# Sorting each token's two expert entries by expert index instead of by weight, with 70 tiles a list instead of 71

## The chip, the cores and the metric

The kernel runs on one core of one Trainium2 chip. The metric is the device time of one execution in microseconds (us), the median of several runs. Engines are named as the profile names them: PE (TensorE matmul), PEld (its weight loads), DVE (VectorE), ACT (ScalarE), POOL (GpSimd), SP (SyncE, which here only issues DMAs).

## What is computed

For 8 batches of 1024 tokens of width 128: a graph attention layer over an adjacency mask with a residual and a norm, and then a mixture of 8 experts in which each token takes the two experts with the largest gate logits. Cut to what matters here:

```python
x = x + gnn(layernorm(x), adj, ...)                 # 4 heads, 1024 x 1024 masked scores
y = layernorm(x)
top_w, top_i = jax.lax.top_k(y @ Wg + bg, 2)        # two experts of each token
top_w = softmax(top_w)
for e in range(8):
    h = gelu(y @ W1[e] + b1[e])                     # 128 -> 512
    out += w_dense[:, e:e + 1] * (h @ W2[e] + b2[e])  # weight is 0 unless e is one of the two
return x + out
```

The sum over a token's two experts does not depend on which of the two is called the first.

## The kernel before

The kernel has two phases.

**Attention phase** (`attention_phase`). A loop of nine bodies, b = 0 to 8, each of 16 units, s = 0 to 15. A unit computes the scores of one block of 128 keys against 512 queries for four heads (PE, L415), clips and masks them (DVE `clip`, L637, two of 128x1024 a unit), exponentiates them (ACT, L500), multiplies by the values (PE `context`, L425) and sums the denominators (PE `denominators`, L434, copied by ACT at L512). Eight units later the transposed result (PE L452) is scaled (DVE `scale`, L659) and added up (POOL `accumulate`, L923). Once in four units PE transposes the denominators (L443) into the same PSUM bank from which L659 reads, so L443 waits for the L659 ahead of it (semaphore `scaled`), and DVE inverts them (L644). What follows for a finished batch (output projection, norms, gate, routing) is woven into the units of the next two bodies, each step at a unit written out by hand in the functions `body` of every engine. All order is fixed in the program: each engine runs its instructions in the order written and waits on semaphores.

**Routing** of batch b - 2 is done in body b by DVE. At s = 2 `choose` takes the two expert indices of each token (`topi`, cast to `topf`), and makes `hot`, a 0/1 table of 8 columns for the first entry and 8 for the second. PE counts ranks from it (`ranks`, L397 and L399), and DVE makes the row at which each entry goes (`take_ranks` L751, `slots` L756 to L760). At s = 6 `entries` makes the two softmax weights out of `egap`, the exponential of the difference of the two logits: the first is 1/(1 + egap), the second egap/(1 + egap). POOL then scatters the rows of the batch into DRAM (`sort_rows`, L1005, one indirect DMA for each of 8 tiles and each of the 2 lists). List 0 holds every token's entry with the larger weight and list 1 the other, each list grouped by expert. POOL also does the second norm's multiply and add (L934, L936) at s = 6. The last batch is routed after the loop, with nothing beside it: `choose`, `entries`, `take_ranks`, `slots`, and then a table of which expert and which DRAM tile each tile of the two lists has (`expert_of`, `list_tile`, L841 to L869). Body 8 has no scores of its own and does the rest of batch 7.

**Expert phase** (`expert_phase`). A loop over NT = 2 * TP tiles of 128 entries, the TP tiles of list 0 and then those of list 1. TP is 71: 8192 tokens are 64 tiles, and the eight experts' last tiles may each be partly full, which can add seven. A tile costs one transpose (L1120), an up projection (L1128) and a down projection (L1138) on PE; the weights are picked by the expert's number. SP loads the rows (L1069), DVE mixes (L1195, L1200), POOL scatters the result (L1102): list 0 into a scratch in the order of list 1, list 1 into the output. SP starts list 1's loads of that scratch (L1074) once all of list 0 has been scattered. Tiles past the real ones are blank rows whose scatter indices lie out of bounds; they are computed all the same.

The constant that the change touches, and the two functions that do:

```python
TP = B * N // P + EX - 1          # L42, 71
NT = 2 * TP                       # L43, 142
```

## Time and profile before

| | us |
|---|---|
| median of 3 runs (lowest, highest) | 961.42 (960.54, 962.41) |
| the profiled execution | 960.51 |
| its span, first to last instruction | 958.4 |
| attention bodies with scores (b = 0 to 7), end about | 590 |
| body 8 and routing of the last batch, up to the first expert matmul | 590 to 668 |
| list 0's tiles | 668 to 813 |
| turn from list 0 to list 1 | 813 to 817 |
| list 1's tiles | 817 to 950 |

The profile's page gives busy time by engine and in 40 slices; a timeline lists single instructions as start, duration, engine, line, operation, tiles, and in square brackets how long the engine was idle before and what ended that. The chain of waits is the work that ended last, followed back. Busy time of PE is modelled.

### The profile page before, as it was taken

What the parts mean: (1) busy time and instruction counts of PE and PEld (TensorE: products, weight loads), DVE (VectorE), ACT (ScalarE), POOL (GpSimd) and SP (SyncE); (2) the same over time, 40 slices, a digit from 0 to 9 for tenths busy, and PEclk for the clock granted to TensorE, in tenths of its full rate; (3) what the DMA queues carried; (4) which work ended last, traced back from release to release, by engine and by line L of the source; (5) the groups of instructions that cost most, each with busy time, mean ns of one, the idle gap of its engine ahead of it and who ended that gap; (6) DMA issues with size and microseconds to landing.
All of it is one profiled execution on the core that took longest, in us unless ns stands there. A gap on an engine that the chain in (4) does not pass through costs nothing. (4 is left out here: it accounts for less than half of the span.)

```text
span 958.4 us, 22623 instructions
## 1 busy us (share of the span) xinstructions
PE 843.1 (88%) x6326; PEld 564.2 (59%) x6326; DVE 724.5 (76%) x1901; ACT 635.3 (66%) x1298; POOL 604.9 (63%) x613
## 2 busy tenths in 40 slices
PE   4599999999999999999999999320999999899996
PEld 1245444544445444445445444220999999899996
DVE  4878888888888888888987997424667776566764
ACT  4497879779779779779779667020656565456653
POOL 4415547478788678788778677675555554455554
PEclk9799999999999999999999999555999999899999
DMA  9574234134234234244134103514554332333340
GB/s 286 141 161 97 62 71 109 43 101 124 64 104 121 65 102 121 66 107 120 40 105 127 35 31 95 176 54 117 132 129 112 108 104 69 106 103 107 95 114 25
DMA packets 94166, 97.06 MB, mean 101 GB/s; under 512 B 18751, under 2 KB 69578, under 8 KB 94048
## 3 DMA queue, kind: packets, MB, share of 16 engines
q1 hardware_dynamic: 82000, 70.63, 29.6%
q0 software_dynamic: 10176, 22.18, 7.1%
q10 hardware_dynamic: 1872, 2.82, 0.9%
q8 instruction: 56, 0.92, 0.4%
q14 instruction: 62, 0.51, 0.2%
HBM read 40.90 MB, written 25.98 MB: 70 GB/s over the span
## 5 line engine op out<-in xcount | busy, mean ns | idle before, releaser
L637 DVE SCALAR_TENSOR_TENSOR probs<-ps_s,cap 128x1024 f32<-128x1024 f32 x256 | 304.9, 1211 | 29.0 <-PE ps_s L415 28.4
L500 ACT ACTIVATE probs<-probs 128x1024 f32<-128x1024 f32 x256 | 258.2, 1052 | 16.6 <-DVE probs L637 15.7
L1168 ACT ACTIVATE hidT<-ps_h,b_now 128x128 f32<-128x128 f32 x568 | 162.0, 368 | 114.3 <-PE ps_h L1128 79.0
L923 POOL TENSOR_TENSOR ctx_n<-ctx_n,prod 128x512 f32<-128x512 f32 x112 | 144.2, 1287 | 78.2 <-DVE prod L659 77.6
L415 PE MATMUL ps_s<-q_stack,k_stack 128*128 128x512 f32 x512 | 158.5, 431 | 11.1 <-DMA k_stack<-ctx_n 5.9
L1128 PE MATMUL ps_h<-xT,w_now 128*128 128x128 f32 x1136 | 153.2, 279 | 4.2 <-DVE xT L1187 4.2
L1138 PE MATMUL ps_y<-probs,hidT 128*128 x1136 | 152.0, 277 | 0.1
L434 PE MATMUL ps_d<-probs,place 128*32 128x512 f32 x1024 | 133.8, 594 | 16.0 <-ACT den_sb L512 15.9
L1128 PEld LDWEIGHTS ps_h<-xT,w_now 128*128 128x128 f32 x1136 | 141.2, 196 | 4.4 <-DVE xT L1187 4.4
L506 ACT ACTIVATE ctx_sb<-ps_c 128x512 f32<-128x512 f32 x128 | 75.8, 592 | 101.1 <-PE ps_c L425 98.3
L1138 PEld LDWEIGHTS ps_y<-probs,hidT 128*128 128x128 f32 x1136 | 139.5, 194 | 0.6 <-issue 0.6
L425 PE MATMUL ps_c<-probs,v_sb 128*32 128x512 f32 x1024 | 137.3, 608 | 0.0
L1176 DVE COPY w_now<-probs 128x512 f32 x142 | 63.5, 447 | 74.6 <-issue 73.1
L1102 POOL DMA_INDIRECT out<-rows x71 | 77.1, 1086 | 63.6 <-issue 35.3
L1102 POOL DMA_INDIRECT mid_scratch<-rows x71 | 71.1, 1001 | 65.1 <-DVE rows L1200 56.6
L452 PEld LDWEIGHTS ps_t<-ident,ctx_sb 128*128 128x128 f32 x512 | 56.5, 143 | 92.6 <-ACT ctx_sb L506 57.0
L415 PEld LDWEIGHTS ps_s<-q_stack,k_stack 128*128 128x128 f32 x512 | 88.6, 192 | 34.3 <-issue 14.2
L659 DVE TENSOR_TENSOR prod<-ps_t,recip 128x512 f32<-128x512 f32 x112 | 76.3, 681 | 29.2 <-issue 23.9
L434 PEld LDWEIGHTS ps_d<-probs,place 128*32 128x32 f32 x1024 | 31.2, 110 | 99.9 <-issue 63.5
L452 PE MATMUL ps_t<-ident,ctx_sb 128*128 128x128 f32 x512 | 84.4, 289 | 3.5 <-DVE prod L659 3.5
L1005 POOL DMA_INDIRECT sorted_scratch<-xy,slot x64 | 63.5, 993 | 25.0 <-issue 19.8
L1005 POOL DMA_INDIRECT sorted_scratch<-xy,slot_sb x64 | 64.0, 1000 | 16.9 <-issue 15.2
(144 smaller groups left out, 1034.0 us busy)
## 6 DMA issues: line engine op xcount, KB each, us to landing
q_stack<-part SPq DMA_DIRECT2D x256, 64.0 KB
k_stack<-part SPq DMA_DIRECT2D x224, 64.0 KB
rows<-sorted_scratch SPq DMA_DIRECT2D x71, 129.0 KB, 2.2
rows<-sorted_scratch SPq DMA_DIRECT2D x71, 65.0 KB, 1.9
rows<-mid_scratch SPq DMA_DIRECT2D x71, 64.0 KB
x_res<-x_dram SPq DMA_DIRECT2D x8, 512.0 KB
x_in<-x_dram SPq DMA_DIRECT2D x7, 512.0 KB, 4.1
probs<-adjT_dram ACTq DMA_DIRECT2D x4, 512.0 KB, 7.2
```

The costliest lines, as they stand in the source:

```text
L415: last = pe.matmul(ps_s[hp][:, n, :], k_stack[par][:, h, j * P:(j + 1) * P], q_stack[par][:, h, half * NQ:(half + 1) * NQ], start=True, st ...
L425: last = pe.matmul(ps_c[DH * h:DH * (h + 1), :], v_sb[par][:, j, DH * h:DH * (h + 1)], probs[:, u % RING, h, :], start=True, stop=True, ti ...
L434: last = pe.matmul(ps_d[DH * h:DH * (h + 1), :], place[:, g_, :], probs[:, u % RING, h, :], start=(g_ == 0), stop=(g_ == GROUP - 1), tile_ ...
L452: last = pe.transpose(ps_t[:, t * P:(t + 1) * P], ctx_sb[:, u % CRING, t * P:(t + 1) * P], ident[:, :])
L500: act.activation(buf, buf, ACT.Exp).then_inc(probs_ready, 1)
L637: dve.scalar_tensor_tensor(out=probs[:, u % RING, 2 * hp:2 * hp + 2, :], in0=ps_s[hp][:, :, :], scalar=-CLIP, in1=c, op0=ALU.max, op1=ALU. ...
L923: pool.tensor_tensor(dst, dst, prod[:, u % 2, :, :], ALU.add).then_inc(summed, 1)
L1005: return pool.indirect_dma_start(out=sorted_dram[k][:, :], out_offset=bass.IndirectOffsetOnAxis(ap=slot[:, t, k:k + 1], axis=0), in_=rows[ ...
L1102: pool.indirect_dma_start(out=dst[:, :], out_offset=bass.IndirectOffsetOnAxis(ap=place[k][:, r, :], axis=0), in_=x2[:, r, :], in_offset=No ...
L1128: last = pe.matmul(ps_h[n % 2][m // 2][:, m % 2 * P:m % 2 * P + P], w1_now[:, n % 2, m * P:(m + 1) * P], xT[:, n % 2, :], start=True, stop ...
L1138: last = pe.matmul(ps_y[n % 2][:, 0:D], hidT[:, n % 2, m, :], w2[:, bass.ds(e, 1), m, :], start=(m == 0), stop=(m == HB - 1))
L1168: act.activation(hidT[:, n % 2, m, :], ps_h[n % 2][m // 2][:, m % 2 * P:m % 2 * P + P], ACT.Gelu, bias=b1_now[:, n % 4, m:m + 1]).then_inc ...
```

## The change

List 0 gets each token's entry with the lower expert index, list 1 the one with the higher index. List 0 then never holds expert 7 and list 1 never holds expert 0, so that seven experts share a list and it has at most 64 + 6 = 70 tiles.

- `TP` goes from 71 to 70, `NT` from 142 to 140. The tables of L852 to L869 get one column fewer a list.
- `choose` gets four DVE instructions of 128x8 ahead of `hot`: the smaller and the larger of the two indices (`expert_f`), and for each list whether its entry is the one of larger weight (`low_is`, 1 or 0). `hot` is made from `expert_f`, after a wait for them.
- `entries` gets three more DVE instructions: `part_w` is max(egap, low_is) for each list (1 for the larger weight's entry, since egap is at most 1, and else egap), 1/(1 + egap) is made in a tile of its own, and both weights are a product of the two.

```diff
-TP = B * N // P + EX - 1
+TP = B * N // P + EX - 2
...
-        topf = sb("topf", [P, T, 2])
+        topf, expert_f = sb("topf", [P, T, 2]), sb("expert_f", [P, T, 2])
+        low_is = [sb(f"low_is{k}", [P, T]) for k in range(2)]
+        part_w, weight_w = [sb(f"part_w{k}", [P, T]) for k in range(2)], sb("weight_w", [P, T])
...
                 if b >= 1:
                     dve.wait_ge(slots_ready, b)
+                for k, lower_or_higher in enumerate((ALU.min, ALU.max)):
+                    ins = dve.tensor_tensor(expert_f[:, :, k], topf[:, :, 0], topf[:, :, 1], lower_or_higher)
+                for k, order in enumerate((ALU.is_lt, ALU.is_gt)):
+                    ins = dve.tensor_tensor(low_is[k][:, :], topf[:, :, 0], topf[:, :, 1], order)
+                step(ins)
                 for k in range(2):
                     ins = dve.tensor_tensor(hot[:, 0:T, k * EX:(k + 1) * EX],
                                             iota_e[:, :].unsqueeze(1).to_broadcast([P, T, EX]),
-                                            topf[:, :, k:k + 1].to_broadcast([P, T, EX]), ALU.is_equal)
+                                            expert_f[:, :, k:k + 1].to_broadcast([P, T, EX]), ALU.is_equal)
...
                 dve.wait_ge(egap_ready, b + 1)
-                step(dve.tensor_scalar(second_w, egap[:, :], 1.0, None, ALU.add))
-                step(dve.reciprocal(first_w, second_w))
-                dve.tensor_tensor(second_w, egap[:, :], first_w, ALU.mult)
+                for k in range(2):
+                    dve.tensor_tensor(part_w[k][:, :], egap[:, :], low_is[k][:, :], ALU.max)
+                step(dve.tensor_scalar(weight_w[:, :], egap[:, :], 1.0, None, ALU.add))
+                step(dve.reciprocal(weight_w[:, :], weight_w[:, :]))
+                dve.tensor_tensor(first_w, part_w[0][:, :], weight_w[:, :], ALU.mult)
+                dve.tensor_tensor(second_w, part_w[1][:, :], weight_w[:, :], ALU.mult)
```

On DVE in body 2, units 2 and 3, there stood before (`prod` is what `scale` writes, `probs` what `clip` writes; in brackets the semaphores waited for):

```order
L724 TENSOR_TENSOR gap<-top 128x8 [waits dve_step]
L725 CAST topf<-topi 128x16
L729 TENSOR_TENSOR hot<-iota_e,topf 128x8x8 [waits dve_step]
L729 TENSOR_TENSOR hot<-iota_e,topf 128x8x8
L659 TENSOR_TENSOR prod<-ps_t,recip 128x512 [waits summed,ctxT_ready,recip_ready]
```

and now, at the same place on DVE:

```order
L726 TENSOR_TENSOR gap<-top 128x8 [waits dve_step]
L727 CAST topf<-topi 128x16
L731 TENSOR_TENSOR expert_f<-topf 128x8 [waits dve_step]
L731 TENSOR_TENSOR expert_f<-topf 128x8
L733 TENSOR_TENSOR low_is<-topf 128x8 x2
L736 TENSOR_TENSOR hot<-iota_e,expert_f 128x8x8 [waits dve_step]
L736 TENSOR_TENSOR hot<-iota_e,expert_f 128x8x8
L661 TENSOR_TENSOR prod<-ps_t,recip 128x512 [waits summed,ctxT_ready,recip_ready]
```

Four instructions and a wait stand ahead of `hot`, and so ahead of the `scale` for which PE's L443 waits.

On DVE at the turn from unit 6 to unit 7 of body 2, before:

```order
L738 TENSOR_SCALAR xy<-egap 128x8 [waits egap_ready]
L739 RECIPROCAL xy<-xy 128x8 [waits dve_step]
L740 TENSOR_TENSOR xy<-egap,xy 128x8 [waits dve_step]
L741 COPY xy<-token_no 128x8
L659 TENSOR_TENSOR prod<-ps_t,recip 128x512 [waits summed,ctxT_ready,recip_ready]
```

and now, on DVE:

```order
L746 TENSOR_TENSOR part_w<-egap,low_is 128x8 [waits egap_ready]
L746 TENSOR_TENSOR part_w<-egap,low_is 128x8
L747 TENSOR_SCALAR weight_w<-egap 128x8
L748 RECIPROCAL weight_w<-weight_w 128x8 [waits dve_step]
L749 TENSOR_TENSOR xy<-part_w,weight_w 128x8 [waits dve_step]
L750 TENSOR_TENSOR xy<-part_w,weight_w 128x8
L751 COPY xy<-token_no 128x8
L661 TENSOR_TENSOR prod<-ps_t,recip 128x512 [waits summed,ctxT_ready,recip_ready]
```

Two instructions come ahead of the old first one and one more behind the reciprocal; the `scale` of unit 7 stands behind them all. The same two places exist in every body from 2 to 8 and once after the loop.

## Rows read from the trace of the kernel before

**Rows 1.** The page: PE's busy share in 40 slices, in tenths.
```profile
PE   4599999999999999999999999320999999899996
```
**Rows 2.** Busy time by stretch: length; PE, PEld, DVE, ACT, POOL; clock; DMA share, GB/s.
```profile
395.00:470.00 75.00, 72.31 (x526) 37.03 (x522) 66.58 (x149) 61.06 (x95) 58.96 (x59) 1.00 0.35 92
...
707.00:812.00 105.00, 104.35 (x935) 104.09 (x934) 74.83 (x273) 62.42 (x221) 54.47 (x55) 1.00 0.39 105
```
**Rows 3.** The chain of waits, in order of time: start, us, what.
```profile
721.43 0.89 PE ps_y L1138 x8
...
806.74 0.89 PE ps_y L1138 x8
...
824.80 0.89 PE ps_y L1138 x8
...
946.35 0.89 PE ps_y L1138 x8
```
**Rows 4.** Timeline of body 4, units 2 and 3 (DVE and PE).
```profile
319.54 0.17 DVE L724 TENSOR_TENSOR gap<-top 128x8 f32<-128x8 f32 x1
319.63 0.17 DVE L725 CAST topf<-topi 128x16 f32<-128x16 uint32 x1
...
319.83 0.36 DVE L729 TENSOR_TENSOR hot<-iota_e,topf 128x64 bf16<-128x64 f32 x2
320.11 0.69 DVE L659 TENSOR_TENSOR prod<-ps_t,recip 128x512 f32<-128x512 f32 x1
...
321.33 1.23 DVE L637 SCALAR_TENSOR_TENSOR probs<-ps_s,cap 128x1024 f32<-128x1024 f32 x1 [0.54 <-PE ps_s L415]
...
321.60 0.60 PE L443 MATMUL ps_t<-ident,den_sb 128*128 128x128 f32 x4
```
**Rows 5.** Timelines of body 5 and of body 7, the same units.
```profile
393.11 0.68 DVE L659 TENSOR_TENSOR prod<-ps_t,recip 128x512 f32<-128x512 f32 x1
...
394.26 0.60 PE L443 MATMUL ps_t<-ident,den_sb 128*128 128x128 f32 x4
...
536.41 0.63 PE L443 MATMUL ps_t<-ident,den_sb 128*128 128x128 f32 x4 [0.20 <-DVE prod L659]
```
**Rows 6.** Timeline of body 4, units 6 and 7 (POOL, DVE, PE).
```profile
337.11 1.09 POOL L934 TENSOR_TENSOR xy<-xy,gamma 128x512 f32<-128x512 f32 x1
...
337.99 0.25 DVE L738 TENSOR_SCALAR xy<-egap 128x8 f32<-128x8 f32 x1
...
338.28 1.09 POOL L936 TENSOR_TENSOR xy<-xy,x_res 128x512 f32<-128x512 f32 x1
338.51 0.90 DVE L740 TENSOR_TENSOR xy<-egap,xy 128x8 f32<-128x8 f32 x1
...
339.40 0.68 DVE L659 TENSOR_TENSOR prod<-ps_t,recip 128x512 f32<-128x512 f32 x1
...
340.38 0.60 PE L443 MATMUL ps_t<-ident,den_sb 128*128 128x128 f32 x4
```
**Rows 7.** Timeline of body 7, units 6 and 7.
```profile
552.82 0.68 DVE L659 TENSOR_TENSOR prod<-ps_t,recip 128x512 f32<-128x512 f32 x1
...
553.64 0.63 PE L443 MATMUL ps_t<-ident,den_sb 128*128 128x128 f32 x4 [0.53 <-DVE prod L659]
```
**Rows 8.** Timeline of body 8: a POOL instruction that met a DVE one.
```profile
611.16 0.39 POOL L886 TENSOR_SCALAR rs_g<-mv_g 128x4 f32<-128x4 f32 x1
611.19 0.28 DVE L756 TENSOR_TENSOR pos<-pos,hot 128x128 f32<-128x128 f32 x1
```
**Rows 9.** Timeline of body 4 behind unit 7: where DVE waits for PE again.
```profile
344.44 0.69 DVE L659 TENSOR_TENSOR ctx_n<-ps_t,recip 128x512 f32<-128x512 f32 x1 [1.55 <-PE ps_t L452]
```
**Rows 10.** Timeline of the last batch's routing.
```profile
647.10 0.36 DVE L729 TENSOR_TENSOR hot<-iota_e,topf 128x64 bf16<-128x64 f32 x2
...
648.40 0.29 DVE L751 TENSOR_TENSOR pos<-ps_x,fill 128x128 f32<-128x128 f32 x1 [0.32 <-PE ps_x L399]
...
651.16 0.75 DVE L852 TENSOR_TENSOR xn<-v_sb,full 128x568 f32<-128x568 f32 x1
```

## The prediction

> **What bounds the kernel now.** I read the page's slices first [rows 1]: PE is at nine tenths in both phases, with a gap between them (slices 28 to 30) in which the last batch is routed. So there are three stages with three limits. In the expert phase the stretch of 707 to 812 us has PE busy for 104.35 of 105 us at full clock, and DVE for 74.83 [rows 2]: there a tile costs what PE takes for it. The chain of waits gives the price [rows 3]: in list 0, from the down projection at 721.43 to the one at 806.74 there are 45 tiles, 85.31 / 45 = 1.896 us; in list 1, from 824.80 to 946.35 there are 64, 121.55 / 64 = 1.899 us. In the attention phase (395 to 470 us) PE is busy for 72.31 of 75 us, DVE for 66.58 and ACT for 61.06 [rows 2]: PE sets the pace, but DVE has only 8 us a body to spare, and they are not where I would need them. In the gap everything is one chain of short instructions, mostly DVE's.
>
> The change takes tiles out of the first kind of stage and puts short DVE instructions into the other two. The sum is made against the profiled execution, 960.51 us, of which 958.4 is the span and 2.1 lies around it; the median of 961.42 lies 0.91 above it and I add that at the end.
>
> **Two tiles fewer.** Every tile is computed, blank or not, so 71 to 70 in each list is 1.896 + 1.899 = **-3.80 us**, all on the path. Routing the reference's own inputs on paper: before 68 and 66 of the 71 tiles hold tokens, after it 66 and 67 of 70 do. So both lists still end in blank tiles (3 and 5 before, 4 and 3 after), and neither the turn between the lists nor the end of the kernel meets another kind of tile than before; I take both as unchanged.
>
> **The four instructions and the wait in `choose`.** Back-to-back instructions of this size start 0.09 us apart (L724 at 319.54, L725 at 319.63) though each is shown as 0.17 long, and a wait for the previous one costs the rest: L725 to L729 is 0.20 [rows 4]. Four more starts at 0.09 less the last, and 0.20 for it with its wait: 3 x 0.09 + 0.20 = 0.47 us, by which `hot` and the `scale` behind it (L659) move.
> In bodies 2, 3, 4 and 6 this is hidden. In body 4 L659 ends at 320.80, and PE takes up L443 at 321.60 because it is busy until then. From an end of L659 to the start of an L443 that waits for it there is 0.14 (body 7: 553.50 to 553.64 [rows 7]). So the slack is 321.60 - 320.94 = 0.66, more than 0.47, and the clip after it (L637) was idle for 0.54 waiting for PE [rows 4]. In body 5 L659 ran later, ended at 393.79, and the slack is 394.26 - 393.93 = 0.33 [rows 5]: 0.14 us comes out. In body 7, which has no next batch to prepare, PE already waits 0.20 for this L659 [rows 5]: all 0.47 comes out. After the loop `hot` is on the chain: PE's ranks wait for it, DVE waits 0.32 for the ranks (L751, [rows 10]), and everything up to the first expert tile follows. All 0.47 comes out again; the three extra instructions of `entries` there take 3 x 0.09 = 0.27 and fit into that 0.32. Together 0.14 + 0.47 + 0.47 = **+1.08 us**. In body 8 DVE then waits for other things for several us (PE is at two or three tenths there [rows 1]), so nothing is counted.
>
> **The three instructions in `entries`.** This is the uncertain part. Taken alone they are 0.27 us, but here they stand beside POOL. In body 4 L740, 8 elements a lane, took 0.90 instead of 0.17: it started at 338.51 and ended at 339.41, just behind the end of POOL's L936 (339.37); L738, started at 337.99, ended at 338.24, just behind the end of L934 (338.20) [rows 6]. So a DVE instruction that reads two SBUF tiles, or is a plain SBUF copy of this kind, waits for a POOL instruction that is under way. Who wins when both want to start: L886 on POOL started at 611.16, DVE's L756 at 611.19; L756 took its usual 0.28 and L886 0.39, ending 0.08 behind L756 [rows 8]. So DVE wins if it starts up to 0.03 us behind POOL.
> The new order in body 4: the first max starts at 337.99 and ends like L738 at 338.24, the second starts at 338.16, the addition at 338.25. L936 starts at 338.28, so both are ahead of it and it is held for about 0.05. The reciprocal did not wait for POOL before and does not now. The first product waits for L936 as L740 did and ends at about 339.46; behind it stands one more product: L659 starts 0.09 + 0.05 = 0.14 us later than at 339.40. Its slack towards L443 is 340.38 - (340.08 + 0.14) = 0.16 [rows 6]. So in bodies 2 to 6, which look alike, nothing comes out; in body 7, where L443 already waits 0.53 for L659 [rows 7], 0.14 does. I add 0.1 for body 8, where POOL itself is on the chain and may be held for a moment: **+0.24 us**.
>
> The Trainium skill, "SBUF — State Buffer", section "SBUF: two separate sides", states it as a lock on a pair of ports shared by DVE and GpSimd: a DVE instruction with two SBUF inputs, or in a two-port mode, and a GpSimd instruction exclude each other, and whichever starts first holds the pair for its whole length. The rows agree with the excluding; with starts taken by the clock L756 should have waited for L886, and did not. Taken strictly for the addition at 338.25 against L936 at 338.28, it gives the same winner by 0.03 us only.
>
> **The table.** L852 takes 0.75 us for 568 elements [rows 10]; eight instructions of that size lose 8 elements each, 8 x 0.75 x 8 / 568 = **-0.08 us**.
>
> **Sum.** -3.80 + 1.08 + 0.24 - 0.08 = **-2.56 us**: the profiled execution to 957.95, the median to 961.42 - 2.56 = **958.9**.
>
> **Does a stall of PE stay lost?** I count them in full. Behind unit 7 DVE waits 1.55 us for PE's L452 [rows 9], so DVE is in step with PE again before it could catch up on its account; PE has no idle time of its own to give.
>
> **Rivals.**
> 1. *POOL wins the race in `entries`* (L936 gets in ahead of the addition). For: the margin is 0.03 us of start times, and I have one row for who wins. Then the addition ends at 339.41, and behind it come 0.03 for the wait, 0.21 + 0.03 for the reciprocal, two products and the copy at 0.09 each less the overlap: L659 starts at about 339.93, 0.53 later. Less the slack of 0.16 that is 0.37 in each of the bodies 2 to 6, 1.85, and 0.53 in body 7: 2.4 instead of 0.14. Net -0.3 us: 961.1, no change. This is where the section cited above would lead if POOL's request counts first. Chance 0.30.
> 2. *Everything in the bodies is hidden or made up for later.* DVE is idle for 8 of 75 us [rows 2], and PE's waits might just move. Then only the 0.47 after the loop counts: -3.80 + 0.47 - 0.08 = -3.4: 958.0. Against: rows 9. Chance 0.13.
> 3. *Slower: `choose` is held up by POOL too.* If POOL's work at s = 2 holds the four new instructions as L936 held L740, by up to 0.73 us (0.90 - 0.17), the shift there is 0.47 + 0.73 = 1.20, and 1.20 - 0.66 = 0.54 comes out in each of bodies 2, 3, 4 and 6, 0.87 in body 5 and 1.20 in body 7, 4.2 us; with rival 1's 2.4 and the rest of the sum, -3.80 + 4.2 + 2.4 + 0.47 + 0.1 - 0.08 = +3.3: 964.7. It decides from 3.9 us of loss in all. Against: L724 and L725 and `hot` took their plain times at 319.54 to 320.19 in body 4 [rows 4]. Chance 0.07.
> 4. *The change doesn't do what it says*, that is, the time of a tile or the turn between lists moves with the new lists. One scatter that lands later at the turn would cost about a tile, 1.9 us, net -0.7: 960.7. Chance 0.05.
>
> **Numbers.** The forecast has 0.45. A measurement of this kernel tells from no change what is above about 0.2%, 1.9 us. The forecast lies 0.6 beyond that: I give it four in five to count as faster, 0.36; rival 2 adds 0.13, the others 0.02: **faster 0.51**. **Slower 0.06** is nearly all rival 3. The rest, **0.43**, is the same. The range from **957.3** to **962.0** takes in rival 2 with 0.7 of scatter below, rivals 1 and 4 with 0.9 above, and leaves out rival 3.
>
> **What would show it.** Tile distance still 1.90 us and 140 tiles. In `entries` of bodies 2 to 7: L936 at its usual 1.09 or a little over, and the addition (L747) short; if instead L747 or the second max lasts about 1.0, rival 1 holds. L443 at s = 7 of bodies 2 to 6 without a wait (forecast) or with one of about 0.4. At s = 3: no wait in bodies 2, 3, 4, 6, about 0.67 in body 7. After the loop, `hot` 0.47 later with the same 0.3 wait for the ranks. Wrong it would be if a body grew by more than 0.5 us, or if the last batch's routing grew by more than 0.7.

## The result, and the profile after

| | before | after |
|---|---|---|
| median (lowest to highest), 10 runs each | 961.94 (958.01 to 963.76) | 956.05 (955.16 to 959.17) |
| the profiled execution | 960.51 | 955.73 |
| ratio, with its 95% interval | | 0.9949 [0.9937, 0.9962] |

The changed kernel is 4.9 us faster by the ratio (3.7 to 6.1). That is below the range of the forecast, 957.3, and the forecast gain of 2.56 us lies outside the interval: the direction was right, the size was not. A second set of runs gave 0.9948 (f2_after below). Single executions of one kernel lie 2 to 8 us apart, so that every figure for a whole kernel comes from several runs, and a profile shows the place of an effect better than its mean size.

In the code after, lines are shifted: L434, L443, L512, L637 and L659 are now L436, L445, L514, L639 and L661, L936 is L946, L1128 and L1138 are L1138 and L1148, and L1102, L1195 and L1200 are L1112, L1205 and L1210.

The page after, PE's busy share and granted clock in 40 slices, answers to [rows 1]; the gap between the phases is in slices 28 to 30 as before:

```profile
PE   4599999999999999999999989330999999899996
...
PEclk8699999999999999999999999655899999999999
```

Busy time by stretch (length; PE, PEld, DVE, ACT, POOL; clock; DMA share, GB/s), for [rows 2]:

```profile
395.00:470.00 75.00, 72.32 (x530) 36.95 (x522) 67.22 (x156) 62.10 (x98) 59.18 (x58) 1.00 0.35 93
700.00:805.00 105.00, 104.19 (x932) 103.84 (x932) 74.92 (x275) 62.70 (x220) 54.40 (x55) 1.00 0.40 107
```

DVE has 0.64 us more to do in these 75 us of the attention phase, and PE is as busy as it was.

The chain of waits after (start, us, what), for [rows 3]:

```profile
711.43 0.89 PE ps_y L1148 x8
...
804.48 0.89 PE ps_y L1148 x8
...
819.76 0.91 PE ps_y L1148 x8
...
940.01 0.89 PE ps_y L1148 x8
```

In list 0 these are 49 tiles, 93.05 / 49 = 1.899 us each; in list 1 63 tiles, 120.25 / 63 = 1.909. So one tile costs what it did (1.896 and 1.899), within 0.01. List 1's 0.01 does not belong to the change: between its down projections at 824.41 and 936.55, f2_after, the same kernel, has 112.14 / 59 = 1.901.

The timeline of body 4, units 2 and 3 (start, us, engine, line, operation, tiles), for [rows 4]:

```profile
319.95 0.17 DVE L727 CAST topf<-topi 128x16 f32<-128x16 uint32 x1
...
320.15 0.24 DVE L731 TENSOR_TENSOR expert_f<-topf 128x8 f32<-128x8 f32 x2
320.31 0.24 DVE L733 TENSOR_TENSOR low_is<-topf 128x8 f32<-128x8 f32 x2
320.58 0.36 DVE L736 TENSOR_TENSOR hot<-iota_e,expert_f 128x64 bf16<-128x64 f32 x2
...
320.86 0.68 DVE L661 TENSOR_TENSOR prod<-ps_t,recip 128x512 f32<-128x512 f32 x1
...
321.93 0.60 PE L445 MATMUL ps_t<-ident,den_sb 128*128 128x128 f32 x4
```

From the cast to `hot` there are now 0.63 us, where there were 0.20: 0.43 for four instructions and a wait (0.47 forecast). L661 ends at 321.54, and PE takes up L445 at 321.93 without a wait: hidden, as forecast.

The same body, units 6 and 7, for [rows 6]. This is the race between DVE and POOL:

```profile
336.92 0.32 DVE L746 TENSOR_TENSOR part_w<-egap,low_is 128x8 f32<-128x8 f32 x2
...
337.17 0.16 DVE L747 TENSOR_SCALAR weight_w<-egap 128x8 f32<-128x8 f32 x1
337.22 1.09 POOL L946 TENSOR_TENSOR xy<-xy,x_res 128x512 f32<-128x512 f32 x1
337.36 0.20 DVE L748 RECIPROCAL weight_w<-weight_w 128x8 f32<-128x8 f32 x1
...
337.60 0.75 DVE L749 TENSOR_TENSOR xy<-part_w,weight_w 128x8 f32<-128x8 f32 x1
...
338.41 0.68 DVE L661 TENSOR_TENSOR prod<-ps_t,recip 128x512 f32<-128x512 f32 x1
...
339.31 0.60 PE L445 MATMUL ps_t<-ident,den_sb 128*128 128x128 f32 x4
```

DVE's addition (L747) starts 0.05 us ahead of POOL's L946 and takes its plain 0.16. The first product (L749) waits until L946 ends, as L740 did before. PE does not wait at L445.

Body 7, where the same two places had no slack, for [rows 5, 7]:

```profile
535.38 0.63 PE L445 MATMUL ps_t<-ident,den_sb 128*128 128x128 f32 x4 [0.63 <-DVE prod L661]
...
552.69 0.63 PE L445 MATMUL ps_t<-ident,den_sb 128*128 128x128 f32 x4 [0.59 <-DVE prod L661]
```

The first wait was 0.20 and was forecast at 0.67; the second was 0.53, forecast 0.67.

The last batch's routing, for [rows 10]:

```profile
646.73 0.36 DVE L736 TENSOR_TENSOR hot<-iota_e,expert_f 128x64 bf16<-128x64 f32 x2
...
648.03 0.29 DVE L761 TENSOR_TENSOR pos<-ps_x,fill 128x128 f32<-128x128 f32 x1
...
650.79 0.74 DVE L862 TENSOR_TENSOR xn<-v_sb,full 128x560 f32<-128x560 f32 x1
```

The cast is at 646.09. `hot` follows it 0.64 us later, and L761 follows `hot` by 1.30, as L751 did (647.10 to 648.40): the three instructions of `entries` went into the 0.32 in which DVE had waited for the ranks.

**Where the 4.7 us between the spans of the two profiled executions lie** (segments between fixed points of the two timelines): up to the cast of body 2 +0.36; bodies 2 to 6 -1.82; body 7 +0.51; body 8 +0.14; routing to the first expert tile +0.56; first tiles -0.27; the rest of list 0 -1.74; the turn, on PE from list 0's last down projection to the fifth of list 1, -0.88; the rest of list 1 -1.30; the end -0.26. The two tiles are in it as -1.74 and -1.30, since at the distances above the remaining tiles took up to 0.01 us longer. Three pieces are in no term of the forecast: the turn, the bodies, and the end, which came out alike in every profile: 9.3 us from PE's last down projection to the last instruction with 71 tiles, 9.1 with 70. Of the bodies' 1.82, most was one wait of 1.62 us in body 4 for a scatter's landing, which another execution of the same kernel before (e4_before) does not have. Against that one the bodies gain 356.61 - 356.16 = 0.45. This 0.45 holds up over the other profiles: with the old code nine of twelve have 356.56 to 356.70 us and the other three, with such a wait of 1.6 to 1.8 us, 358.0 to 358.1; with the code of the change six of seven have 356.14 to 356.27 and one 356.43 (f3_two_more, below, left out).

### The profile page after: what moved, and what is told of

It is laid out like the page before. It is cut to its first block and busy times, and to the rows that moved or that the text cites. A ratio compares the mean times of both kernels' runs of the same rounds, so it can differ in the third digit from the quotient of the medians.

```text
span 953.7 us, 22535 instructions
## 1 busy us (share of the span) xinstructions
PE 839.4 (88%) x6292; PEld 559.5 (59%) x6292; DVE 726.7 (76%) x1947; ACT 633.7 (66%) x1290; POOL 603.3 (63%) x611
## 5 line engine op out<-in xcount | busy, mean ns | idle before, releaser
L639 DVE SCALAR_TENSOR_TENSOR probs<-ps_s,cap 128x1024 f32<-128x1024 f32 x256 | 305.1, 1213 | 27.7 <-PE ps_s L417 25.6
L1138 PE MATMUL ps_h<-xT,w_now 128*128 128x128 f32 x1120 | 150.2, 278 | 3.8 <-DVE xT L1197 3.8
L1148 PE MATMUL ps_y<-probs,hidT 128*128 x1120 | 149.6, 277 | 0.5 <-ACT hidT L1178 0.4
L436 PE MATMUL ps_d<-probs,place 128*32 128x512 f32 x1024 | 134.4, 597 | 15.9 <-ACT den_sb L514 15.7
L1138 PEld LDWEIGHTS ps_h<-xT,w_now 128*128 128x128 f32 x1120 | 138.4, 195 | 4.0 <-DVE xT L1197 4.0
L1148 PEld LDWEIGHTS ps_y<-probs,hidT 128*128 128x128 f32 x1120 | 136.8, 193 | 1.5 <-issue 0.9
L1112 POOL DMA_INDIRECT out<-rows x70 | 76.0, 1086 | 62.5 <-issue 31.9
L1112 POOL DMA_INDIRECT mid_scratch<-rows x70 | 69.8, 997 | 64.5 <-DVE rows L1210 56.5
L661 DVE TENSOR_TENSOR prod<-ps_t,recip 128x512 f32<-128x512 f32 x112 | 76.2, 680 | 28.3 <-issue 23.0
L436 PEld LDWEIGHTS ps_d<-probs,place 128*32 128x32 f32 x1024 | 31.2, 110 | 99.8 <-issue 63.6
```

Source lines behind the costliest of these rows:

```text
L436: last = pe.matmul(ps_d[DH * h:DH * (h + 1), :], place[:, g_, :], probs[:, u % RING, h, :], start=(g_ == 0), stop=(g_ == GROUP - 1), tile_ ...
L639: dve.scalar_tensor_tensor(out=probs[:, u % RING, 2 * hp:2 * hp + 2, :], in0=ps_s[hp][:, :, :], scalar=-CLIP, in1=c, op0=ALU.max, op1=ALU. ...
L1112: pool.indirect_dma_start(out=dst[:, :], out_offset=bass.IndirectOffsetOnAxis(ap=place[k][:, r, :], axis=0), in_=x2[:, r, :], in_offset=No ...
L1138: last = pe.matmul(ps_h[n % 2][m // 2][:, m % 2 * P:m % 2 * P + P], w1_now[:, n % 2, m * P:(m + 1) * P], xT[:, n % 2, :], start=True, stop ...
L1148: last = pe.matmul(ps_y[n % 2][:, 0:D], hidT[:, n % 2, m, :], w2[:, bass.ds(e, 1), m, :], start=(m == 0), stop=(m == HB - 1))
```

## The experiments

I held four theories against each other. **A**: a tile costs 1.9 us wherever it is, and the instructions what the forecast says. **B**: 71 tiles a list are themselves too dear, for something at the turn. **C**, its mechanism: a load of PE's instructions falls into the turn with 71 tiles and delays the landing of list 0's last scatter. **D**: the added instructions or the new lists have a price or a gain of their own. The texts of e1 to e4, written first, use letters of their own: their "my theory" is A with the instructions' price, their rival A is D's new lists, their rival B is B, and their rival C says that the instructions cost nothing.

Times below are medians, with the number of runs; a difference is the ratio to the kernel before, measured beside it, times 961.

### The parts alone

**e1_tiles**: only the constant.

```diff
-TP = B * N // P + EX - 1
+TP = B * N // P + EX - 2
```

> Old lists (by weight) and old DVE code, but 70 tiles a list instead of 71; the reference's inputs fill 68 and 66, so nothing is cut off. My theory (the change gains what two tiles take, 3.8 us, pays about 1 us on DVE, and the rest of the measured 4.9 us is something else): -3.8 us, ratio 0.9960. Rival A (the measured gain beyond 2.6 us comes from the new lists, whose scatters land sooner): -3.8 us here too. Rival B (a list one tile shorter also shortens the turn between the lists or the end): -5 to -6 us, ratio 0.9945.

Measured: 954.47 (7 runs), 0.993 [0.9907, 0.9953]: -6.7 us, where A says -3.8 and even the interval (-8.9 to -4.5) leaves that out.

**e2_ops**: the added instructions with 71 tiles, with operands by which the lists stay as they were.

```diff
-dve.tensor_tensor(expert_f[:, :, k], topf[:, :, 0], topf[:, :, 1], lower_or_higher)
+dve.tensor_tensor(expert_f[:, :, k], topf[:, :, k], topf[:, :, k], lower_or_higher)
-for k, order in enumerate((ALU.is_lt, ALU.is_gt)):
-    ins = dve.tensor_tensor(low_is[k][:, :], topf[:, :, 0], topf[:, :, 1], order)
+for k, order in enumerate((ALU.is_equal, ALU.is_gt)):
+    ins = dve.tensor_tensor(low_is[k][:, :], topf[:, :, 0], topf[:, :, 0], order)
```

> Old lists, 71 tiles, but all seven added DVE instructions and the wait, fed with operands that give the old order (the smaller and larger of an index and itself, 1 and 0 for low_is). My theory: +1.0 to +1.3 us, ratio 1.0012: PE's wait at L443 in body 7, unit 3, grows by 0.4 to 0.5, hot comes 0.45 later after the loop, bodies 2 to 6 do not grow. Rival A: the same. Rival C (the added instructions cost nothing over ten runs, or even help by moving others out of step): 0 or below, ratio 1.000 or less.

Measured: 961.91 (12 runs), 1.0012 [0.9997, 1.0028]: +1.2 us (-0.3 to +2.7).

**e3_lists**: the whole change, but with 71 tiles.

> The whole change but 71 tiles a list. My theory: like the run with the instructions alone, +1.0 to +1.3 us. Rival A (the new lists' scatters land sooner): 1 to 2 us less than that run, so -0.9 to +0.2 us, and no wait of L704 in body 4 for the scatter. Rival B: +1.0 to +1.3 us.

Measured: 963.95 (12 runs), 1.0027 [1.0011, 1.0043]: +2.6 us. From here to the whole change, again two tiles, it is 961 x (1.0027 - 0.9948) = 7.6 us.

**e4_before**: the kernel before once more, to see how far two measurements of one kernel lie apart.

> The kernel before once more, for a second profile and for the width of the comparison. Ratio 1.000 by all. If the wait for the scatter at L702 in body 4 (1.62 us in the first profile) is there again, it belongs to the kernel (rival A); if it is gone or in another body, it is scatter of single executions (my theory).

Measured: 962.02 (12 runs), 1.0014 [0.9997, 1.0031]. So a difference of 1 to 1.5 us between two medians means nothing, and e2 is not told from zero. The wait of 1.62 us in body 4 is gone, as expected if it is scatter of single executions. The instructions did two things that can be seen in the traces. PE's waits in body 7 grew as in the changed kernel. And a wait in body 6 got shorter. In e4_before PE waits at the denominators

```profile
479.39 1.06 PE L434 MATMUL ps_d<-probs,place 128*32 128x512 f32 x8 [1.38 <-ACT den_sb L512]
```

and in the changed kernel at the same place

```profile
478.50 1.06 PE L436 MATMUL ps_d<-probs,place 128*32 128x512 f32 x8 [1.18 <-ACT den_sb L514]
```

From the cast of body 6 to that of body 7 it is 71.56 us in e4_before and 71.23 after (71.24 in e2_ops). I had not expected a gain from more instructions, and why that wait gets shorter is not settled.

### How the time goes with the number of tiles

**f1_tiles73**: old lists and code, 73 tiles. **f2_after**: the changed kernel again, beside it.

> Old lists and code with 73 tiles a list, 4 tiles more in all, every added one blank. If a tile costs what PE takes for it (1.90 us) and the run with 70 tiles had luck: +7.6 us, ratio 1.0079. If a tile costs more than its matmuls in an execution as it is timed (the run with 70 gave -6.7 us for 2 tiles, 3.3 each): +13 us, ratio 1.014. If 70 tiles is special (where the tables and rows lie, which slot of the ring of 12 the second list begins in): +7.6 us here, and again -6 for 70 tiles.

> The changed kernel once more. By my theory (-3.8 us for the tiles, +0.6 to +1.1 for the instructions) it lies 2.6 to 3.2 us below the kernel before, ratio 0.997; by the rival (two tiles fewer give 6 us or more) 5 us, ratio 0.995, as first measured.

Measured: f1 967.0 (6 runs), 1.0063 [1.0044, 1.0082], +6.1 us (4.2 to 7.9); f2 956.07 (6 runs), 0.9948 [0.9928, 0.9968].

**g1_tiles72** and **g2_tiles70_again**: the same with 72 and with 70 tiles.

> Old lists and old routing code, 72 tiles a list in place of 71, so two more blank tiles in all. Theory A (a tile costs 1.9 us wherever it stands): +3.8 us over the kernel before, 965.3. Theory B (with 71 tiles a list the time is itself about 2 to 3 us too high, for a reason at the turn between the lists, where the last scatter of list 0 landed in 2.3 to 4.1 us with 71 tiles and in 2.3 to 2.5 with 70 or 73): only +1 to +2 us, 962.5 to 963.5, and the landing at the turn near 2.4.

> Old lists and old routing code, 70 tiles a list: the same kernel as e1_tiles, for a second pair of numbers. Theory A: -3.8 us, 957.7. Theory B: -6 to -7 us, 954.7 to 955.7, as in e1_tiles.

Measured: g1 963.93 (12 runs), 1.0024 [1.0011, 1.0038]; g2 954.26 (6 runs), 0.9924 [0.9905, 0.9942]. Together, against 71 tiles:

| tiles a list | by 1.9 us a tile | measured |
|---|---|---|
| 70 | -3.8 | -6.7, -7.3 |
| 72 | +3.8 | +2.3 |
| 73 | +7.6 | +6.1 |

From 70 to 73, six tiles, it is 13.1 us by the middle of the 70s, where six tiles cost 11.4. At 1.9 us a tile, 72 and 73 lie on one line, 71 lies 1.5 us above it and 70 some 1.7 below it, and each point has a width of 1.3 to 2.2 us to either side. So the step from 71 to 70 is the one that is too large, and the times don't say whether 71 is too dear or 70 too cheap. The same step with the added instructions or the whole change in both kernels gives -7.2 (e2_ops to g3_ops_70, below) and -7.6 (e3_lists to f2_after). B is supported as a surplus at this step. Its text for 72 tiles also expected a landing near 2.4 us at the turn. That missed: the scatter before the last landed in 4.28.

**g3_ops_70**: e2_ops with 70 tiles, that is, the change without the new order of the entries.

> All added DVE instructions, but with operands by which the lists stay as they were (list 0 holds the larger weights), and 70 tiles a list: the change without the new order of entries. If the lists themselves have no part in the time it equals the changed kernel, 956.0, and lies 0.6 to 1.1 us over g2_tiles70_again. If the new lists cost or save something, it is the difference between this kernel and the changed one. The expert phase should show list 1 at 1.899 us a tile either way.

Measured: 955.61 (5 runs), 0.9937 [0.992, 0.9954], -6.1 us. That is 1.2 above g2 and 1.1 below f2_after, neither outside the widths. It has 1.909 us a tile in list 1 with the old lists, as the changed kernel's profile has, so that this small difference is not the lists'. For D there are four small differences: the instructions +1.2 twice (e2, and g3 against g2), the new order of the entries +1.4 and +1.1 (e3 against e2, f2_after against g3). None is outside the widths, and none is a gain, so neither explains why the change gained more than forecast.

### What falls into the turn

From here on the turn is the time from the start of list 0's last scatter to the first mix of list 1; by this measure it is 5.59 us in the kernel before and 5.17 after. In e2_ops, the longest (timeline, POOL and DVE):

```profile
812.36 0.97 POOL L1112 DMA_INDIRECT mid_scratch<-rows  x1 [0.94 <-DVE rows L1210]
...
819.39 0.35 DVE L1210 SCALAR_TENSOR_TENSOR rows<-y,rows 128x128 f32<-128x128 f32 x1 [6.31 <-DMA rows<-mid_scratch]
```

and in the changed kernel:

```profile
809.05 0.97 POOL L1112 DMA_INDIRECT mid_scratch<-rows  x1 [0.94 <-DVE rows L1210]
...
814.22 0.35 DVE L1210 SCALAR_TENSOR_TENSOR rows<-y,rows 128x128 f32<-128x128 f32 x1 [4.44 <-DMA rows<-mid_scratch]
```

7.03 against 5.17 us. The landing of the scatter stands in the chains of waits. In e2_ops it is

```profile
812.36 4.12 DMA mid_scratch<-rows
```

and in the changed kernel

```profile
809.05 2.34 DMA mid_scratch<-rows
```

and in the kernel before

```profile
811.35 2.78 DMA mid_scratch<-rows
```

The DMA queues in e2_ops between 814 and 815 us (queue, kind: packets, MB, share of 16 engines) show what was under way:

```profile
q1 hardware_dynamic: 129, 0.06, 24.7%
q8 instruction: 1, 0.02, 7.9%
q0 software_dynamic: 30, 0.00, 2.1%
```

and in the changed kernel over the whole turn, 809 to 814.2:

```profile
q1 hardware_dynamic: 609, 0.28, 21.4%
q0 software_dynamic: 32, 0.00, 0.4%
```

One packet of kind "instruction" on queue 8 keeps one of the 16 DMA engines busy for 7.9% x 16 = 1.3 us here. Of the 32 packets of the scatter (q0), 30 had started by 814.7 us and the last two between 815.2 and 815.5, as the instruction packet ended. Such packets take 0.9 to 1.8 us and come about every 11 us in the expert phase (14 to 20 us apart across the turn). With 71 tiles one came 1.1 to 2.2 us behind the start of the last scatter in every profile with PE's stream as it was, with 72 at its start, and with 70 tiles 7 to 10 us behind it, after the turn. To test whether it is the cause, PE's instruction stream was moved.

**h1_shift71** and **h2_shift70**: small matmuls ahead of PE's first transpose, 43 with 71 tiles and 22 with 70.

```diff
             pe.wait_ge(w_in, len(weights["probs"]) * 16)
+            for _ in range(43):
+                pe.matmul(ps_x[0][:, 0:8], ident[:, :], ident[:, 0:8], start=True, stop=True)
             turn_x(0)
```

> The kernel before with 71 tiles, and 43 small matmuls of PE (128x8, into a bank that the first transpose overwrites) while it waits for the expert phase's first rows, so that PE's instruction stream lies 86 instructions later, about two tiles. Theory C (with 71 tiles a load of PE's instructions falls into the turn between the lists, 1.2 to 2.0 us behind the start of the last scatter, and delays its landing): the instruction packet of queue 8 moves to 4 us ahead of the last scatter, the time from the last scatter to the first mix of list 1 falls from 5.2 to 7.0 us (mean of four profiles 6.1) to 5.2 to 5.4, and the whole is 0.9 us below the kernel before, less up to 1 us if the 43 matmuls delay the first transpose. If all that 71 tiles cost too much comes from there, 2 us below. Theory A (nothing special in 71 tiles, the surplus is scatter): no difference, or +0.5 to +1 for the matmuls, and turns between 5.2 and 7.0 as before.

> 70 tiles a list with the old lists and code, and 22 of the small matmuls, so that the instruction stream of PE stands at the end of list 0 as it does in the kernel before. Theory C: the instruction packet falls into the turn, the time from last scatter to first mix is 5.2 to 7.0 us, and the whole is 0.9 us (up to 2) above 70 tiles alone (954.3): 955.2 to 956.5. Theory A: 954.3, or up to 0.5 more for the matmuls, and a turn of 5.2 to 5.4.

Measured: h1 973.31 (4 runs), h2 960.80 (12 runs). In f32 each matmul ran as two passes of 0.21 us, each with a weight load: the trace has 86 and 44 passes. So PE's stream was moved by 172 and 88 instructions, twice what the two texts say, and the first down projection came some 14 and 5 us later behind the last cast; the whole times are no test. The turns are: 5.23 us in h1, with the packet at 818.8, 4.6 us ahead of the last scatter (823.40); 5.58 in h2, with the packet at 812, just behind the start of the last scatter (811.82); there the scatter before it, started at 809.91, landed in 4.15.

**i1_shift71_small**, **i2_shift70_small**, **i3_shift71_more**: the same with 43, 22 and 64 matmuls in bf16 with 16 columns.

```diff
+            for _ in range(43):
+                pe.matmul(ps_x[0][0:16, 0:16], ident[:, 0:8].bitcast(BF16), ident[:, 0:8].bitcast(BF16),
+                          start=True, stop=True)
```

> The kernel before, 71 tiles, with 43 bf16 matmuls of 16 columns on PE ahead of its first transpose of rows: in h1_shift71 the 43 of f32 took 0.22 us each and delayed the start by 12 us. In bf16 with 16 columns an estimate is a quarter, 2 to 3 us, which PE has while it waits for the rows. Theory C: the load of PE's instructions leaves the turn, last scatter to first mix is 5.2 to 5.4 us, and the whole is 0.9 us below the kernel before (up to 2 if the turn carries all of what 71 tiles cost too much): 959.1 to 960.3. Theory A: no difference.

> 70 tiles, old lists and code, with 22 of the bf16 matmuls, 44 instructions or one tile, so that PE's instruction stream stands at the end of list 0 as it does with 71. Theory C: the instruction packet falls into the turn, last scatter to first mix takes 5.2 to 7.0, and the whole lies 0.9 to 2 us above 70 tiles alone (954.3): 955.2 to 956.3. Theory A: 954.3.

> As i1_shift71_small with 64 bf16 matmuls, 128 instructions or three tiles: a second place outside the turn. Theory C: as i1, a turn of 5.2 to 5.4 us and 0.9 to 2 us below the kernel before, plus what the matmuls may delay the start (up to 1 us). Theory A: no difference, plus the same.

Measured: i1 958.9 (12 runs), 0.9969 [0.9952, 0.9986], -3.0 us; i2 957.48 (11 runs), 0.9952 [0.9933, 0.9971], -4.6; i3 961.35 (12 runs), 0.9997 [0.998, 1.0014], -0.3. The matmuls took 1.22, 0.70 and 1.75 us in all and were over 1.1 to 2.2 us before PE's first rows landed, so they delayed nothing there.

In i1 the packet has moved to 807 to 808 us, ahead of the last scatter at 809.15:

```profile
q1 hardware_dynamic: 135, 0.06, 25.1%
q8 instruction: 1, 0.02, 8.4%
q0 software_dynamic: 15, 0.00, 1.0%
```

and the chain has the landing as

```profile
809.15 2.55 DMA mid_scratch<-rows
```

In i2, with 70 tiles, it has been moved in, to 811 to 812:

```profile
q8 instruction: 1, 0.02, 6.9%
q1 hardware_dynamic: 14, 0.01, 5.6%
q0 software_dynamic: 30, 0.00, 2.7%
```

and the last scatter, which lands in 2.3 to 2.5 us in all profiles with 70 tiles and the packet outside the turn, lands late:

```profile
809.94 3.48 DMA mid_scratch<-rows
```

Since only PE's instructions were added, the packets on queue 8 are PE's. Over all profiles, one of each run, the turn takes, with the packet in it, 5.59, 5.16, 7.03, 6.76, 5.46, 5.58, 6.37 and 6.63 us, mean 6.07; without it (12 profiles) 5.17 to 5.45 and once 5.76, mean 5.32. The means lie 0.75 us apart, and the effect does not strike each time: in e4_before the packet came 2.2 us behind the scatter's start, when its 32 packets were through, and the turn was 5.16.

A second queue of this kind, queue 14, is a rival that the runs can answer. Its packets of 8 KB did not move with PE's stream, and with the old code and 71 tiles one came 0.9 us behind the last scatter each time. The turn is 5.26 us on the mean with neither packet in it (9 profiles), 5.48 with queue 14's alone (i1, i3, h1; the 5.76 is i3's), 5.79 with both (3) and 6.24 with queue 8's alone (5). So the larger part goes with queue 8.

In the whole times i1 (-3.0) and i2 (2.7 above g2) go the way of C, by more than its texts expected and more than the turn explains, and i3 missed it both ways (-0.3, with 1.6 either way, and a turn of 5.76 where 5.2 to 5.4 was expected). C is shown as a mechanism, with 0.75 us between the means; what the rest of the surplus is stays open. The profiles of i2 and i3 also had a wait of 1.81 and 1.61 us for a scatter's landing in body 3, of the kind that the profile before had in body 4.

The Trainium skill, "DMA: Bandwidth & Descriptors", section "Queues, rings and completion order", says that the increment that reports a DMA as done lands only behind every earlier write of that DMA engine, across its queues. The turn agrees as far as it can show it: with two of 32 packets behind the instruction packet, the scatter landed in 4.12 us in place of 2.34.

### The race, and the gap in body 8

**f3_two_more**: the changed kernel with two more instructions of the same kind ahead of the addition in `entries`, so that POOL's L946 (here L949) gets in first.

```diff
                 for k in range(2):
                     dve.tensor_tensor(part_w[k][:, :], egap[:, :], low_is[k][:, :], ALU.max)
+                for k in range(2):
+                    dve.tensor_tensor(spare_w[k][:, :], egap[:, :], low_is[k][:, :], ALU.max)
```

> The changed kernel with two more instructions of 128x8 with two SBUF inputs in entries, ahead of the addition (their results are not used). The addition then starts about 0.13 us behind POOL's L946 in bodies 2 to 6, where it now starts 0.05 ahead. If the one that asks first gets the port (my reading): the addition lasts about 1.0 instead of 0.16, the reciprocal and the rest come behind it, L661 starts about 0.45 later and PE's L445 of unit 7 waits 0.2 to 0.3 in bodies 2 to 6: +1.2 to +2 us against the changed kernel. If DVE gets ahead of a POOL instruction that has just begun: the two are hidden in the wait of the first product, L661 does not move.

Measured: 959.93 (10 runs), 0.9991 [0.9974, 1.0008], 3.9 us above the changed kernel beside it. POOL, DVE and PE in body 4:

```profile
338.50 1.14 POOL L949 TENSOR_TENSOR xy<-xy,x_res 128x512 f32<-128x512 f32 x1
338.61 1.06 DVE L750 TENSOR_SCALAR weight_w<-egap 128x8 f32<-128x8 f32 x1
...
341.01 0.63 PE L446 MATMUL ps_t<-ident,den_sb 128*128 128x128 f32 x4 [0.20 <-DVE prod L662]
```

The addition starts 0.11 us behind POOL's instruction and lasts 1.06 in place of 0.16. Bodies 2 to 6 grow by 2.4 us together (358.54 against 356.16 from cast to cast) and body 7 by 0.5; the text above had expected 1.2 to 2 in all. The waits at L446 are shown as 0.20 to 0.24 in these bodies, but from the denominators ahead of it PE reaches L446 0.36 us later than in the changed kernel (body 4: 337.38 to 341.01, and 336.04 to 339.31), where rival 1 had 0.37. In body 4 the wait at those denominators is 0.20 longer as well (1.38 against 1.18). This is rival 1 with its price, in a kernel with two instructions more than it was worked out for. It was 0.05 us of start times away from the changed kernel.

**f4_weights_later**: the changed kernel, but SP starts the 4 MB load of the expert weights only when the last output projection has been read.

```diff
             sp.wait_ge(den_ready, UNITS * B)
+            sp.wait_ge(wo_taken, 2 * B - 1)
             for dst, name in weights["probs"]:
```

> The changed kernel; SP sends off the expert weights (two loads, 4.2 MB, now at 594 us) only when DVE has done L704 of the last batch's first half, which in all profiles waits 4.7 to 5.8 us for the landing of a scatter issued at 598.3. If that scatter is held up by the weights' load: L704 starts at about 601.5 instead of 605, and all behind it moves with it, -3 us (ratio 0.997 against the changed kernel, 0.992 against the kernel before). If the scatter's landing takes as long in any case: 0. If the load then collides with the listing of the last batches or is late for the first tile at 668: a gain below 1 or a loss.

Measured: 952.71 (6 runs), 0.9911 [0.9892, 0.9929], 3.4 us below the changed kernel. In body 8 of the changed kernel the first mix of batch 7 stands behind the landing of one small scatter, which shares the DMA engines with the weights:

```profile
604.95 0.69 DVE L704 TENSOR_TENSOR xy<-ps_x,xn_bo 128x512 f32<-128x512 f32 x1 [5.16 <-DMA sorted_scratch<-xy,slot]
```

and in f4_weights_later:

```profile
602.34 0.69 DVE L705 TENSOR_TENSOR xy<-ps_x,xn_bo 128x512 f32<-128x512 f32 x1 [0.91 <-DMA sorted_scratch<-xy,slot]
```

The windows say the same (DMA share and GB/s are the last two numbers). From 595 to 606 us the DMA engines were busy for 0.98 of the time in the changed kernel:

```profile
595.00:606.00 11.00, 2.59 (x22) 2.09 (x21) 4.57 (x28) 0.81 (x2) 6.96 (x6) 0.78 0.98 289
```

and for 0.22 in f4_weights_later, where the load comes at 606:

```profile
595.00:606.00 11.00, 5.91 (x47) 4.24 (x40) 5.82 (x32) 1.97 (x4) 8.55 (x8) 0.85 0.22 64
606.00:616.00 10.00, 3.27 (x14) 2.15 (x14) 8.33 (x31) 1.65 (x4) 8.95 (x11) 0.50 1.04 338
```

**h3_before_weights_later**: the same wait in the kernel before.

> The kernel before with one wait more on SP's queue, by which the load of the expert weights starts only when the output projection's last half of batch 7 has been read. In the changed kernel this saved 3.4 us (f4_weights_later). The same is expected here, -3.4 us, 958.0, with a wait of about 0.9 us in place of 4.7 to 5.8 at DVE's L702 in body 8. If less comes out, the two gains share something.

Measured: 956.41 (6 runs), 0.9945 [0.9925, 0.9965], -5.3 us, with 1.39 us of wait at L703 and a turn of 6.63. From body 8's cast to the last one it is 4.1 us less than in e4_before (45.05 against 49.16), and in f4_weights_later 4.3 less than in the changed kernel (45.02 against 49.30). So the gain does not depend on the change, as far as these runs resolve it.

**g4_flags_behind**: f4_weights_later, and `low_is` made behind `hot`.

> The changed kernel with the load of the expert weights held back as in f4_weights_later, and with the two instructions that make low_is moved behind hot, so that only two new ones stand ahead of it. Expected: L445 at s = 3 of body 7 waits 0.63 still or 0.1 less, since the scale stands behind low_is all the same; after the loop hot comes 0.18 us earlier and so does all that follows. 0.2 us below f4_weights_later, 952.5: too little to be told apart in the time, but the time from the cast to the first transposed tile in the profile should be 22.3 in place of 22.5.

Measured: 951.64 (5 runs), 0.9903 [0.9884, 0.9923]. The fastest kernel of the study, 9.3 us below the one before, though the step itself gave nothing: `hot` comes 0.48 behind the cast in place of 0.64, but then DVE is busy with `low_is` and `entries` until the ranks can be taken, 1.93 behind the cast (1.94 after). What wins here is the wait of f4_weights_later.

## Why the prediction was wrong in size

- **What bounds the kernel**: right. Both phases are PE's, and what came out in the attention phase came out where PE waited for a `scale`.
- **Two tiles fewer, -3.80**: this is the step that failed. The price of a tile held (1.899 and 1.909 against 1.896 and 1.899). What failed is the sentence that "neither the turn between the lists nor the end of the kernel meets another kind of tile than before; I take both as unchanged". As far as the runs show it, the turn changed by what was in flight beside it, not by its tiles. The constant alone gave -6.7 and -7.3 in place of -3.80. Of the 3 us beyond the price of the tiles, PE's instruction packet in the turn accounts for 0.75, between the means of 8 and 12 profiles, and the end of the kernel for 0.26; about 2 us stay open. Single profiles can't place them: e1_tiles and g2_tiles70_again are one kernel, and their spans are 957.6 and 952.3 us, with 1.8 of the difference ahead of the cast of body 2 and 3.05 between the first down projection and the last scatter of list 0.
- **`choose`, +1.08**: by terms, 0.47 for the four instructions was 0.43. Body 7's wait grew by 0.43 (0.47 forecast), the routing behind the loop by 0.44 up to `hot` (0.47 forecast). The 0.14 in body 5 did not come out. Instead bodies 2 to 6 came out 0.45 us shorter, by a shorter wait in body 6 that the forecast has no term for.
- **`entries`, +0.24**: right in mechanism. DVE won the race in bodies 2 to 7 and no PE wait appeared at unit 7 of bodies 2 to 6; body 7's grew by 0.06 and not by 0.14. The +0.1 for body 8 was 0.14 in the profiled pair, which is less than the 0.5 by which body 8 differs between the changed kernel's two profiles (49.30 and 48.81).
- **The table, -0.08**: 0.75 to 0.74 for one instruction, as forecast and too small to matter.
- **"I count PE's stalls in full"**: borne out by f3_two_more: with L446 0.36 us later, bodies 2, 3, 5 and 6 grew by 0.41 to 0.45 each, and the median is 3.9 us higher. But the 0.45 by which bodies 2 to 6 got shorter in the changed kernel shows that a later `scale` can also go with a shorter wait elsewhere.
- **Rival 1** (POOL wins): did not happen in the change. f3_two_more brought it about, and with 2.9 us in the bodies, against 2.4 worked out, its price was nearly right. A chance of 0.30 was fair, and the forecast's side of the race had some luck: the margin was 0.05 us.
- **Rival 2** (all hidden) gave 958.0 and was nearer than the forecast, but not for its reason: body 7's waits are there.
- **Rival 3** (`choose` held up by POOL): L731 to L736 took their plain times.
- **Rival 4** named the right place, the turn, and one scatter that lands later there, but only with the sign of a loss. The kernel before was the one whose scatter landed late in its profile, which stands in none of the rows that I had drawn on (2.78 us, above; in e4_before, the same kernel, 2.32).

Corrected sum: -3.8 for the tiles, -0.75 for the turn, -0.3 for the end, +0.43 + 0.44 for `choose`, -0.45 in the bodies, +0.2 for `entries` and body 8: -4.2, within the interval of -3.7 to -6.1. To this comes what is open at the step from 71 to 70 tiles.

## What to carry to other kernels

When a loop count changes, everything behind it meets the background traffic at another phase: before taking a turn between stages as unchanged, look at what else is on the DMA queues there, and look at its duration in more than one execution. Measure the constant alone as well, since here it gave more than its tiles cost. Price a stall at the place where slack ends (body 7, the code behind the loop), not per instruction; two instructions more can flip a race that costs 3 us. And where a small transfer's landing is on the path, hold back the large load beside it: one semaphore wait gave 3.4 and 5.3 us, about the price of two tiles.

## What the runs showed of the hardware

- A small DVE instruction is held by a POOL instruction under way too, and the start decides to within 0.1 us: the addition passed when 0.05 us ahead of POOL's start (0.16 us long), and was held to POOL's end when 0.11 behind (1.06). L756, 0.03 behind in [rows 8], was not held. The addition has one SBUF input and a constant. The Trainium skill, "SBUF — State Buffer", section "SBUF: two separate sides", names DVE instructions with two SBUF inputs or in a two-port mode as those that take part; L750 belongs to them by its behaviour.
- PE's instructions arrive as packets of 16 KB on a DMA queue (queue 8, which moved with PE's stream), about every 11 us in the expert phase and 0.9 to 1.8 us long. With one beside it, the scatter that the turn waits for landed 2.3 to 4.3 us after its start (8 profiles), and without 2.3 to 2.6 and once 2.9 (12 profiles).
- The wait for one small scatter's landing in body 8 was 4.7 to 5.9 us beside a 4 MB load (17 profiles), and 0.9 to 1.4 once the load was moved (3 profiles).
